# A maximum for each batch's keys, and batch 0's keys and queries projected among batch 1's MLP tiles

## The chip, the cores and the metric

One program on one core of one Trainium2 chip. Five engines of the core take part: TensorE (PE, with its weight loads as PEld), VectorE (DVE), ScalarE (ACT), GpSimd (POOL) and SyncE (SP), which issues most DMAs. The metric is the device time of one execution in microseconds (us); lower is better.

## What is computed

Two batches of 512 tokens with 128 features. Each batch first goes through a mixture of gated MLPs (a shared one and two chosen by a router), then through attention with random features over 16 heads of 64, a feed-forward layer and two layer norms, and then batch 0 through a second mixture of 8 experts.

```python
y = sum_over_chosen(w * gelu(x @ gate) * (x @ up) @ down) + shared(x)
q, k, v = y @ Wq, y @ Wk, y @ Wv
def feats(data, proj, is_query):
    dash = einsum('bnhd,md->bnhm', data * dn, proj)
    diag = sum(data ** 2, -1, keepdims=True) * dn * dn / 2
    mx = max(dash, -1) if is_query else max(dash)       # keys: one maximum over both batches
    return ratio * (exp(dash - diag - mx) + EPS_KERN)
kv  = einsum('bnhm,bnhd->bhmd', kf, v)
num = einsum('bnhm,bhmd->bnhd', qf, kv)
den = einsum('bnhm,bhm->bnh', qf, sum(kf, axis=1))
out1 = layernorm(y + (num / den) @ Wo)
x1 = x + layernorm(out1 + elu(out1 @ W1 + b1) @ W2 + b2)
out = x1 + moe(x1 @ c2 + bias)
```

## The kernel before

Four tables of steps, one for each of PE, ACT, DVE and POOL (`ORDER`, lines 76 to 109), set by hand or by a planner the order in which each engine issues its work; semaphores join the engines, so an engine that meets a step whose input is late waits with everything behind it. The numbers behind a name are tiles: `c_in 0-23` are the first halves of the MLPs, six passes (shared for each batch, then two chosen ones for batch 0, two for batch 1) of four tiles; `c_out` the second halves. A `c_in` tile is two products of three passes each (`mm3`, lines 710 to 714: a float32 product made of three products of rounded parts), evicted by a gelu on ACT and a multiplication on DVE (line 965). For the three passes each weight block is split into a rounded part (ACT, `w_split`) and a rest (POOL line 548, or DVE line 956 for the first gate block and the experts). Block 0 needs the second half of `shared_gate`, whose DMA the ACT queue issues (line 607).

The attention has these steps. `fold_vo` and `fold_m` multiply the weights of attention together. `y` and `y_tok` make the split and the transposed form of the MLP's output. `k_proj i` and `q_proj i` (i = token tile, 0 to 3 in batch 0, 4 to 7 in batch 1) project a tile, for each half of the heads a product for the squares (`pj`, evicted by ACT as `sq`) and one for the features (`dd`, evicted by DVE line 999 for keys, by ACT as `qf` for queries); DVE sums the squares (lines 1002, 1026) and POOL subtracts them (lines 560, 575). `k_max` finds the maximum of all 16 tiles' halves: a reduction on DVE (line 1007), a transpose on PE (line 809), a reduction on DVE (line 1010), a product with -1 on PE (line 812) and a copy on DVE (line 1013) into `nkmx`. `k_exp` (ACT) needs it for every tile. `k_sum` adds a batch's key features on POOL (line 569), `ks` sums them over the tokens on PE (line 829) into `ksB` (DVE line 1034). `g` is yT times the key features (line 822), `kvo` brings in the folded weights. `q_exp` is the exponential on ACT and the product with `ksB` on POOL (`prod`, line 581); `q_den` on DVE divides (lines 1045 to 1053), `q_tr` transposes on PE, `attn` multiplies. `x_bias` (lines 1017, 1018) adds two biases to x in SBUF. `attn_sum`, `ln_stat`, `ln_norm` (line 1090: four operations, SBUF to SBUF), `ln_out`, `w1`, `elu`, `w2`, `enc_sum` are the layer norms and the feed-forward layer. Steps `ln_norm` and `ln_stat` count 0 and 1 in batch 0, 2 and 3 in batch 1. `c2`, `f_in`, `f_out`, `f_sum` are the last mixture.

In the stretch that matters PE takes the steps in this order: all MLP tiles, `k_proj 0-7`, `k_max`, `q_proj 0-3`, `ks 0`, `g 0`, `q_proj 4`, `q_tr 0`, `kvo 0`, and so on. PSUM has 8 banks: 0 to 3 hold the MLP's gate and up products, 4 and 5 its outputs, 6 and 7 the folds; the projections run over banks 0 to 3.

Of the kernel before, what the change touches and what calls it, by code (L numbers as in the profile page):

```python
# [15 lines left out]
ALU = mybir.AluOpType  # L16
# [61 lines left out]
        c_in 0-1, c_out 0, c_in 2-3, c_out 1, c_in 4-6, c_out 2-6, c_in 7-8, c_out 7, c_in 9-10, fold_vo 0, c_out 8,  # L78
        fold_vo 1-3, c_in 11, c_out 9-10, c_in 12-13, c_out 11-12, c_in 14-15, c_out 13-14, c_in 16-19, fold_m 0-1,
        c_out 15-17, c_in 20, c_out 18, c_in 21-22, c_out 19-20, c_in 23, y_tok 0, c_out 21-23, k_proj 0-3, fold_m 2-3,  # L80
        k_proj 4-7, k_max 0, y_tok 1, k_max 1, q_proj 0-3, ks 0, g 0, q_proj 4, q_tr 0, kvo 0, q_tr 1, attn 0-1, q_tr 2,
        q_proj 5, q_tr 3, attn 2, ks 1, attn 3, g 1, ln_norm 0, w1 0-3, w2 0-3, q_proj 6-7, ln_norm 1, q_tr 4, c2 0,
        f_in 0, kvo 1, f_in 1-2, f_out 0-1, f_in 3-4, f_out 2, f_in 5, f_out 3, f_in 6-7, f_out 4, q_tr 5, attn 4,
        q_tr 6, f_in 8, f_out 5, f_in 9, f_out 6-7, f_in 10-11, f_out 8-9, q_tr 7, f_in 12-13, attn 5-7, f_out 10-13,
        f_in 14-15, ln_norm 2, f_in 16-17, w1 4-5, f_in 18, f_out 14-15, f_in 19-20, f_out 16, f_in 21, w1 6-7,
        f_out 17-20, f_in 22, w2 4, f_out 21, f_in 23, w2 5-7, f_in 24-25, f_out 22-24, f_in 26-27, f_out 25,
        f_in 28-29, f_out 26-27, f_in 30-31, ln_norm 3, f_out 28-31""",
    "scalar": """
        router 0, c_in 0, w_split 0-1, c_in 1-3, w_split 2-3, c_in 4-10, fold_vo 0-2, w_split 4, c_in 11, w_split 5-7,
        c_in 12-18, fold_vo 3, c_in 19, fold_m 0, w_split 8-10, y 0, w_split 11, c_in 20, w_split 12, c_in 21, fold_m 1,  # L90
        c_in 22-23, w_split 13, k_proj 0-1, y 1, k_proj 2-3, fold_m 2-3, k_proj 4-6, exp_table 0, k_proj 7, k_exp 0-1,
        q_proj 0, k_exp 2-3, q_proj 1-3, q_exp 0, k_exp 4-7, q_exp 1-3, g 0, q_proj 4, q_tr 0, kvo 0, q_tr 1-2,
        q_proj 5, q_tr 3, q_exp 4, g 1, w1 0-2, elu 0-1, w1 3, elu 2-3, q_proj 6, w_split 14, q_proj 7, w_split 15-17,
        q_exp 5-6, f_in 0, q_tr 4, f_in 1, w_split 18, f_in 2, w_split 19-20, f_in 3-4, kvo 1, f_in 5-7, q_exp 7,
        q_tr 5, f_in 8-11, q_tr 6-7, f_in 12-16, w_split 21, w1 4, f_in 17-18, w1 5, f_in 19, elu 4, f_in 20-21, w1 6-7,
        elu 5-7, f_in 22-31""",
    "vector": """
        router 0, x_split 0, route 0, c_in 0, w_split 0, c_in 1-2, x_split 1, c_in 3-21, c2_acc 0-1, fold_m 0, c_in 22,
        c2_acc 2-4, c_in 23, moe_coef 0, fold_m 1, y_tok 0, c2_acc 5-6, k_proj 0-3, fold_m 2-3, k_proj 4-7, k_max 0-2,
        y_tok 1, c2_acc 7, q_proj 0-3, ks 0, q_den 0-3, x_bias 0, attn_sum 0, q_proj 4, attn_sum 1, q_proj 5, ks 1,  # L100
        attn_sum 2-3, ln_stat 0, q_den 4, ln_norm 0, ln_out 0, w1 0-2, elu 0-1, w1 3, elu 2-3, enc_sum 0, ln_stat 1,
        q_proj 6, ln_norm 1, w_split 14, ln_out 1, w_split 15-16, c2 0, f_base 0, q_proj 7, q_den 5, w_split 17,
        f_sum 0, q_den 6, w_split 18-19, q_den 7, attn_sum 4, f_sum 1, attn_sum 5-7, ln_stat 2, w_split 20, ln_norm 2,
        f_sum 2, ln_out 2, w1 4-5, f_sum 3, elu 4, w1 6, elu 5, w1 7, elu 6-7, w_split 21, f_sum 4, enc_sum 1,
        ln_stat 3, ln_norm 3, f_coef 0-1, f_sum 5, f_coef 2, ln_out 3, f_coef 3, f_sum 6-7""",
    "gpsimd": """
# [1076 lines left out]
```

## Time and profile before

| what | us |
| --- | --- |
| time of 3 runs: median, lowest, highest | 241.6, 240.5, 242.62 |
| profiled execution: its own time | 242.07 |
| profiled execution: span from the first to the last instruction | 240.3 |
| TensorE busy in the span | 225.9 (94%) |
| VectorE, ScalarE, GpSimd busy | 155.7, 130.1, 98.1 |

The span and all rows below are of the profiled execution; 1.8 us of its time lie outside the span. A matmul's recorded end is modelled and overlaps the next one's start, so PE is read by starts and by its stated waits.

### The profile page before, as it was taken

How to read it: one execution, taken by the hardware profiler on the slowest of the kernel's cores; microseconds unless marked ns; L12 is line 12 of the kernel's file. 1: busy time of each engine (PE TensorE's matmuls, PEld its weight loads, DVE VectorE, ACT ScalarE, POOL GpSimd, SP SyncE). 2: the span in 40 equal slices, each digit the busy share in tenths (PEclk: the TensorE clock that was granted, in tenths of full speed). 3: DMA queues.
4: the chain of work that ended last, by engine and by line, in shares of the span. 5: the costliest groups of instructions: out<-in, count | busy, mean ns of one | idle time of the engine just before them, and what ended most of it. 6: DMA issues, size and time to landing. Idle time of an engine off the chain costs nothing.

```text
span 240.3 us, 3166 instructions
## 1 busy us (share of the span) xinstructions
PE 225.9 (94%) x1029; PEld 159.0 (66%) x1029; DVE 155.7 (65%) x314; ACT 130.1 (54%) x208; POOL 98.1 (41%) x74
## 2 busy tenths in 40 slices
PE   8999999999999996899989997977999999999995
PEld 5475776786678884574779643864767696548664
DVE  0751402323999895696999995799389628336655
ACT  2651353267336465999655315496578512698340
POOL 2240326009107778899995644050904005100100
PEclk9999999999999999999999999998899999999999
DMA  4399985101100000000620107300010101010002
GB/s 148 98 233 232 318 268 177 41 4 45 44 3 0 3 0 0 0 0 3 241 112 3 33 0 257 137 0 3 0 44 0 48 0 44 6 42 0 0 0 87
DMA packets 16960, 16.06 MB, mean 67 GB/s; under 512 B 1304, under 2 KB 13592, under 8 KB 16816
## 3 DMA queue, kind: packets, MB, share of 16 engines
q1 hardware_dynamic: 16368, 15.34, 21.7%
q10 hardware_dynamic: 576, 0.52, 0.7%
q8 instruction: 8, 0.13, 0.2%
q14 instruction: 8, 0.07, 0.1%
HBM read 15.32 MB, written 0.54 MB: 66 GB/s over the span
## 4 chain that ended last, share of the span: by engine, by line
PE 71%; DVE 14%; POOL 8%; issue 4%; DMA 2%; ACT 1%; SPq 0%; POOLq 0%; ACTq 0%
PE bank L712 11%; PE bank L714 11%; PE bank L713 11%; PE bank L914 10%; PE bank L753 9%; POOL qf L575 3%; PE bank L878 3%; PE bank L857 3%; PE bank L822 3%; PE bank L870 3%; PE bank L718 2%; DVE dpair L1045 2%; POOL kfs L569 2%; DMA lg<-in_cond 2%; PE bank L763 2%
## 5 line engine op out<-in xcount | busy, mean ns | idle before, releaser
L712 PE MATMUL bank<-xy,wring 128*128 128x512 f32 x76 | 40.1, 527 | 1.7 <-issue 1.7
L603 ACT ACTIVATE qf<-bank 128x512 f32<-128x512 f32 x40 | 23.9, 598 | 30.0 <-PE bank L714 27.1
L603 ACT ACTIVATE hs<-bank 128x512 f32<-128x512 f32 x32 | 19.0, 597 | 27.1 <-PE bank L714 24.3
L714 PE MATMUL bank<-xy,wring 128*128 128x512 f32 x76 | 30.1, 396 | 0.0
L713 PE MATMUL bank<-xy,wring 128*128 128x512 f32 x76 | 30.1, 395 | 0.0
L548 POOL TENSOR_TENSOR wring<-fbuf,wring 128x512 fp32r<-128x512 f32 x13 | 16.8, 1317 | 28.8 <-ACT wring L603 28.8
L965 DVE SCALAR_TENSOR_TENSOR hs<-bank,rt_w,qf 128x512 f32<-128x512 f32 x16 | 12.0, 750 | 25.6 <-PE bank L714 22.3
L712 PE MATMUL bank<-wring,xy 128*128 128x512 f32 x64 | 26.4, 412 | 1.9 <-ACT sq L603 1.2
L603 ACT ACTIVATE sq<-bank 128x512 f32<-128x512 f32 x32 | 19.1, 597 | 16.0 <-PE bank L714 14.0
L914 PE MATMUL bank<-hs,dring 128*128 128x512 f32 x56 | 26.5, 592 | 0.0
L714 PE MATMUL bank<-wring,xy 128*128 128x512 f32 x64 | 25.0, 391 | 0.0
L713 PE MATMUL bank<-wring,xy 128*128 128x512 f32 x64 | 25.0, 390 | 0.0
L597 POOL TENSOR_TENSOR rstd<-veps,nhalf 128x4 f32<-128x4 f32 x4 | 4.5, 1113 | 45.9 <-DVE veps L1081 45.9
L753 PE MATMUL bank<-hs,dring 128*128 128x512 f32 x48 | 22.7, 595 | 0.3 <-DVE hs L965 0.3
L581 POOL TENSOR_TENSOR prod<-qf,ksB 128x1024 f32<-128x1024 f32 x8 | 19.2, 2425 | 7.3 <-ACT qf L603 7.1
L712 PEld LDWEIGHTS bank<-xy,wring 128*128 128x128 f32 x76 | 14.3, 188 | 11.0 <-issue 8.2
L575 POOL TENSOR_TENSOR qf<-qf,qmd 128x512 f32<-128x512 f32 x16 | 16.5, 1049 | 12.0 <-DVE qmd L1028 12.0
L713 PEld LDWEIGHTS bank<-xy,wring 128*128 128x128 f32 x76 | 14.4, 189 | 7.4 <-issue 5.5
L560 POOL TENSOR_TENSOR kf<-kf,kdiag 128x1024 f32<-128x1024 f32 x8 | 15.1, 1910 | 4.0 <-DVE kdiag L1002 4.0
L714 PEld LDWEIGHTS bank<-xy,wring 128*128 128x128 f32 x76 | 14.4, 189 | 3.3
L712 PEld LDWEIGHTS bank<-wring,xy 128*128 128x128 f32 x64 | 12.0, 188 | 5.7 <-ACT sq L603 1.8
L857 PEld LDWEIGHTS bank<-kvo,fbuf 128*128 128x128 f32 x128 | 14.8, 192 | 1.2 <-issue 1.1
(137 smaller groups left out, 432.8 us busy)
## 6 DMA issues: line engine op xcount, KB each, us to landing
dring<-in_moe_w SPq DMA_DIRECT2D x8, 256.0 KB, 2.6
kf<-ce_scratch SPq DMA_DIRECT2D x1, 2048.0 KB, 7.3
kf<-in_moe_w SPq DMA_DIRECT2D x8, 256.0 KB, 4.2
fbuf<-in_skill_gate SPq DMA_DIRECT2D x4, 256.0 KB, 6.4
fbuf<-in_skill_up SPq DMA_DIRECT2D x4, 256.0 KB, 6.7
...
```

The lines of the kernel that those rows point to most:

```text
L548: g.tensor_tensor(block(key, 1), arrival(i)[0], block(key, 0).bitcast(F32), ALU.subtract).then_inc(s_w, 1)
L560: g.tensor_tensor(heads(kf[:, i, :]), heads(kf[:, i, :]), per_head(kdiag[:, i, :], H), ALU.subtract).then_inc(s_karg, 1)
L575: g.tensor_tensor(q, q, per_head(qmd[:, i, u * HH:(u + 1) * HH], HH), ALU.subtract).then_inc(s_qarg, 1)
L581: g.tensor_tensor(prod[:, i % 2, :], qf[:, i % 4, :], ksB[:, :], ALU.mult).then_inc(s_prod, 1)
L603: return nc.scalar.activation(out, in_, f, **k)
L712: mm(out, lhs(1), rhs(0), start=start, stop=False)
L713: mm(out, lhs(0), rhs(1), start=False, stop=False)
L714: return mm(out, lhs(0), rhs(0), start=False, stop=stop)
L753: mm(ybank[b][:, :], down[:, i % C * P:(i % C + 1) * P], hs[:, i % HBUF, :], start=(k is None and i % C == 0), stop=(i + 1 == last_down[b] ...
L857: ins = mm(bank[6 + i % 2][:, 0:P], qT[:, a, j * P:(j + 1) * P], kvo[:, a * P:(a + 1) * P], start=(a == 0), stop=(a == PAIRS - 1))
L914: mm(bank[2 + e % 2][:, :], w2e[:, c * P:(c + 1) * P], hs[:, i % HBUF, :], start=(c == 0), stop=(c == C - 1)).then_inc(s_y2, 1)
L965: v.scalar_tensor_tensor(out=hs[:, i % HBUF, :], in0=up[i % 2][:, :], scalar=1.0 if k is None else rt_w[:, b, k:k + 1], in1=gl[:, i % 2, : ...
```

## The change

The keys of each batch get a maximum of their own: `k_max` runs twice (steps 0 to 2 for batch 0, 3 to 5 for batch 1), each `k_exp` uses its batch's `nkmx`, and a common factor `kscale = exp(max of the batch - common maximum)` comes later: `k_all` on DVE takes the common value, `k_scale` on ACT the two factors, and they multiply `G` and `ksB`. For batch 0, ACT first copies G raw, and the new DVE step `g_scale` multiplies it in place, SBUF to SBUF; for batch 1 the factor is the scale of the ACT copy. Batch 0's keys and queries no longer need batch 1's output, so `k_proj 0-3` and `q_proj 0-3` stand among `c_in 18-23`; they use a ring of three side banks (6, 7, 4). Two weight blocks get room of their own (`wextra`), the loads of wk stand ahead of those of the last two MLPs, and the gelu's output moves from `qf` to `prod`. All four tables are new.

```diff
 ORDER = {
     "tensor": """
...
+        c_out 15, c_in 17-19, k_proj 0, c_out 16, k_proj 1, c_out 17, k_proj 2-3, c_in 20-21, fold_m 2, k_max 0,
+        fold_m 3, c_in 22, k_max 1, c_out 18, y_tok 0, c_in 23, c_out 19-21, q_proj 0-1, c_out 22-23, q_proj 2-3,
+        k_proj 4, y_tok 1, k_proj 5-7, g 0, k_max 2-3, ks 0, kvo 0, q_proj 4, q_tr 0, q_proj 5, q_tr 1, attn 0, q_tr 2,
...
+        def proj_bank(r, dd):
+
+            group, k = divmod(r, 2 * TPB)
+            n = 2 * k + dd
+            return bank[SIDE[n % 3]] if group < 2 else bank[n % 4] if group == 2 else bank[n % QRING]
...
                 elif name == "k_exp":
                     act.wait_ge(s_karg, i + 1)
-                    act.wait_ge(s_nkmx, 1)
-                    fn(kf[:, i, :], kf[:, i, :], ACT.Exp, bias=nkmx[:, :]).then_inc(s_kf, 1)
+                    b = i // TPB
+                    act.wait_ge(s_nkmx, b + 1)
+                    fn(kf[:, i, :], kf[:, i, :], ACT.Exp, bias=nkmx[:, b:b + 1]).then_inc(s_kf, 1)
+                elif name == "k_scale":
+
+                    act.wait_ge(s_nkall, 1)
+                    fn(kscale[:, :], nkmx[:, :], ACT.Exp, scale=-1.0, bias=nkall[:, :]).then_inc(s_ksc, 1)
...
                 elif name == "ks":
 
                     pe.wait_ge(s_kfs, (i + 1) * (TPB - 1))
-                    pe.wait_ge(*((s_qT, 2 * TPB) if i else (s_yk, B)))
+                    pe.wait_ge(*((s_qT, 2 * TPB) if i else (s_Graw, 2)))
...
+                elif name == "k_all":
+
+                    dve.wait_ge(s_nkmx, B)
+                    v.tensor_reduce(nkall[:, :], nkmx[:, :], AX_X, ALU.min).then_inc(s_nkall, 1)
+                elif name == "g_scale":
+
+                    dve.wait_ge(s_Graw, 2)
+                    dve.wait_ge(s_ksc, 1)
+                    dve.wait_ge(s_epsy, 1)
+                    for u in range(2):
+                        us = slice(u * HALF, (u + 1) * HALF)
+                        v.tensor_scalar(G[:, us], G[:, us], kscale[:, 0:1], epsy[:, 0:1], ALU.mult, ALU.add).then_inc(s_Gev, 1)
...
                         if i:
                             dve.wait_ge(s_prod, i * TPB)
-                        v.tensor_scalar(ksB[:, u * HALF:(u + 1) * HALF], ksbank[i][u][:, :], S * EPS_KERN, None, ALU.add).then_inc(s_ksev, 1)
+                        if i == 0 and u == 0:
+                            dve.wait_ge(s_ksc, 1)
+                        v.tensor_scalar(ksB[:, u * HALF:(u + 1) * HALF], ksbank[i][u][:, :], kscale[:, i:i + 1], S * EPS_KERN, ALU.mult,
+                                        ALU.add).then_inc(s_ksev, 1)
```

Three places where instructions have moved. First ACT at the start of the program. `rt_e` is the router's exponential, `qf` the gelu's output of the first MLP tiles, `wring<-fbuf` a weight block's rounded part (the first one is `w_split 0`). Before:

```order
L603 ACT_TABLE_LOAD
L603 ACTIVATE rt_e<-rt_e 128x16 [waits s_rts]
L603 ACT_TABLE_LOAD
L603 ACTIVATE qf<-bank 128x512 [waits s_gate]
L603 ACTIVATE wring<-fbuf 128x512 [waits d_g0,d_st0]
L603 ACTIVATE wring<-fbuf 128x512 [waits d_u0,d_st1]
L603 ACTIVATE qf<-bank 128x512 [waits s_gate]
```

The same place now; the gelu's output is called `prod` here:

```order
L652 ACT_TABLE_LOAD
L652 ACTIVATE warm<-ones 128x1 [waits s_const]
L652 ACTIVATE rt_e<-rt_e 128x16 [waits s_rts]
L652 ACTIVATE wring<-fbuf 128x512 [waits d_g0,d_st0]
L652 ACT_TABLE_LOAD
L652 ACTIVATE prod<-bank 128x512 [waits s_gate] x2
L652 ACTIVATE wring<-fbuf 128x512 [waits d_u0,d_st1]
```

`w_split 0`, which waits for the DMA semaphore d_st0, now stands ahead of the second table load and of both gelus; `w_split 1` stands behind them.

Second DVE between batch 0's last key and query reductions and the first `q_den`. `ksB` is the sum of the key features, `dpair<-prod` the first operation of `q_den 0`. Before:

```order
L1026 TENSOR_REDUCE qpair<-sq 128x8
L1028 TENSOR_REDUCE qmd<-qpair 128x8
L1034 TENSOR_SCALAR ksB<-bank 128x512 x2
L1039 TENSOR_REDUCE bank<-ksB 128x16
L1041 TENSOR_SCALAR dpair<-bank 128x64
L1045 TENSOR_REDUCE dpair<-prod 128x16
```

Now:

```order
L1045 COPY yk<-bank 128x512
L1038 SCALAR_TENSOR_TENSOR c2b<-tbuf,lg,c2b 128x128
L1063 TENSOR_REDUCE kmx<-kmaxp 128x1
L1066 TENSOR_REDUCE kmx<-bank 1x1
L1069 COPY nkmx<-bank 128x1
L1073 TENSOR_REDUCE nkall<-nkmx 128x1
L1081 TENSOR_SCALAR G<-G,kscale,epsy 128x512 x2
L1105 TENSOR_SCALAR ksB<-bank,kscale 128x512 x2
L1111 TENSOR_REDUCE bank<-ksB 128x16
L1113 TENSOR_SCALAR dpair<-bank 128x64
L1117 TENSOR_REDUCE dpair<-prod 128x16
```

The maximum of batch 1, the common value and the scaling of G now stand ahead of `ksB`, and with it of every `q_den`.

Third POOL around the second layer norm of batch 0. `rstd<-veps` is `ln_stat`, `qf<-qf,qmd` the subtraction of `q_proj` (two for each tile), `prod<-qf,ksB` the product of `q_exp`. Before:

```order
L594 TENSOR_TENSOR kfs<-kfs 128x512
L597 TENSOR_TENSOR rstd<-veps,nhalf 128x4
L575 TENSOR_TENSOR qf<-qf,qmd 128x512 x4
L581 TENSOR_TENSOR prod<-qf,ksB 128x1024 x3
L597 TENSOR_TENSOR rstd<-veps,nhalf 128x4
```

Now:

```order
L643 TENSOR_TENSOR kfs<-kfs 128x512
L646 TENSOR_TENSOR rstd<-veps,nhalf 128x4
L624 TENSOR_TENSOR qf<-qf,qmd 128x512 x2
L630 TENSOR_TENSOR prod<-qf,ksB 128x1024 x2
L624 TENSOR_TENSOR qf<-qf,qmd 128x512 x2
L630 TENSOR_TENSOR prod<-qf,ksB 128x1024
L646 TENSOR_TENSOR rstd<-veps,nhalf 128x4
```

The products of tiles 5 and 6 now stand directly behind tile 6's two subtractions, ahead of those of tile 7.

## Rows read from the trace of the kernel before

**Rows 1.** The page: busy time of each engine, share of the span, instructions
```profile
PE 225.9 (94%) x1029; PEld 159.0 (66%) x1029; DVE 155.7 (65%) x314; ACT 130.1 (54%) x208; POOL 98.1 (41%) x74
```

**Rows 2.** Busy time by stretches: PE, PEld, DVE, ACT, POOL, clock, DMA share, GB/s
```profile
90.00:100.00 10.00, 7.04 (x31) 4.70 (x30) 6.18 (x18) 7.05 (x10) 8.12 (x5) 1.00 0.00 0
...
160.00:170.00 10.00, 6.93 (x50) 5.02 (x49) 8.65 (x16) 7.01 (x11) 2.94 (x4) 0.83 0.01 2
```

**Rows 3.** Timeline of ACT at the start: start, duration, line, operation, idle before
```profile
6.15 1.28 ACT L603 ACT_TABLE_LOAD   x1
...
7.94 1.14 ACT L603 ACTIVATE wring<-fbuf 128x512 fp32r<-128x512 f32 x2
```

**Rows 4.** The issue and the landing of the second half of shared_gate
```profile
1.67 0.45 ACTq L607 DMA_DIRECT2D fbuf<-in_shared_gate  x1
...
fbuf<-in_shared_gate ACTq DMA_DIRECT2D x1, 128.0 KB, 6.0
```

**Rows 5.** Timelines of DVE, POOL and PE up to 11.1 us
```profile
8.28 0.69 DVE L965 SCALAR_TENSOR_TENSOR hs<-bank,qf 128x512 f32<-128x512 f32 x1
...
9.16 1.55 POOL L548 TENSOR_TENSOR wring<-fbuf,wring 128x512 fp32r<-128x512 f32 x1 [7.14 <-ACT wring L603]
...
11.09 0.39 PE L713 MATMUL bank<-xy,wring 128*128 128x512 f32 x1
```

**Rows 6.** Timelines of PE and DVE from the last key projection to 100.5 us
```profile
92.13 0.27 PE L809 MATMUL bank<-ident,kmx 128*1 128x128 f32 x1 [1.47 <-DVE kmx L1007]
...
93.21 0.16 DVE L1013 COPY nkmx<-bank 128x1 f32<-128x1 f32 x1 [0.49 <-PE bank L812]
...
95.48 0.50 PE L712 MATMUL bank<-wring,xy 128*128 128x512 f32 x1 [0.72 <-POOL wring L548]
...
100.41 0.50 PE L712 MATMUL bank<-wring,xy 128*128 128x512 f32 x1 [1.18 <-ACT sq L603]
```

**Rows 7.** Timelines of PE and DVE, from ks 0 to g 1
```profile
106.66 1.88 PE L829 MATMUL bank<-kfs,ones 128*128 128x512 f32 x4
108.38 7.03 PE L822 MATMUL bank<-kf,yk 128*128 128x512 f32 x16
...
109.22 1.28 DVE L1034 TENSOR_SCALAR ksB<-bank 128x512 f32<-128x512 f32 x2
...
114.19 1.22 DVE L1045 TENSOR_REDUCE dpair<-prod 128x16 f32<-128x1024 f32 x1 [2.17 <-POOL prod L581]
...
117.10 1.21 DVE L1045 TENSOR_REDUCE dpair<-prod 128x16 f32<-128x1024 f32 x1
...
130.10 1.03 PE L718 MATMUL bank<-ident,qf 128*128 128x128 f32 x8
...
137.19 7.10 PE L822 MATMUL bank<-kf,yk 128*128 128x512 f32 x16 [0.40 <-DVE ksB L1034]
```

**Rows 8.** Timeline of POOL and DVE around x_bias
```profile
123.67 4.88 POOL L569 TENSOR_TENSOR kfs<-kfs,kf 128x1024 f32<-128x1024 f32 x2
...
125.80 0.52 DVE L1017 TENSOR_SCALAR xT<-xT,vec 128x512 f32<-128x512 f32 x1
126.24 2.60 DVE L1018 TENSOR_SCALAR xT<-xT,vec 128x512 f32<-128x512 f32 x1
```

**Rows 9.** Timelines of DVE, ACT, POOL and PE around batch 0's two ln_norm steps
```profile
143.04 1.11 DVE L1090 TENSOR_SCALAR tbuf<-tbuf,mv,rstd 128x128 f32<-128x128 f32 x4
...
157.97 0.63 ACT L603 ACTIVATE wring<-kf 128x512 fp32r<-128x512 f32 x1
...
159.65 1.84 DVE L1090 TENSOR_SCALAR tbuf<-tbuf,mv,rstd 128x128 f32<-128x128 f32 x4
159.78 1.11 POOL L575 TENSOR_TENSOR qf<-qf,qmd 128x512 f32<-128x512 f32 x1 [0.34 <-DVE qmd L1028]
...
165.84 0.61 PE L712 MATMUL bank<-xy,wring 128*128 128x512 f32 x1 [1.68 <-issue]
```

**Rows 10.** Groups of POOL by line: busy time and mean ns of one
```profile
L581 POOL TENSOR_TENSOR prod<-qf,ksB 128x1024 f32<-128x1024 f32 x8 | 19.2, 2425 | 7.3 <-ACT qf L603 7.1 <-issue 0.2
```

More of the change, by code:

```diff
@@ L77 @@
     "tensor": """
[L78 to L87, printed above, removed]
@@ L88 @@
-    "scalar": """
[L89 to L96, printed above, removed]
@@ L97 @@
-    "vector": """
[L98 to L105, printed above, removed]
+        c_in 0-1, c_out 0, c_in 2-5, c_out 1-4, c_in 6-8, c_out 5-6, c_in 9-10, fold_vo 0-1, c_out 7-8, c_in 11,
@@ new lines @@
+    "vector": """
+        router 0, x_split 0, route 0, w_split 0, c_in 0-1, x_split 1, c_in 2-11, c2_acc 0-1, c_in 12, moe_coef 0,
+        c_in 13-15, x_bias 0, c_in 16-17, fold_m 0-1, c2_acc 2, c_in 18, k_proj 0, c_in 19, k_proj 1-3, k_max 0,
+        c_in 20, c2_acc 3, c_in 21, k_max 1-2, fold_m 2, c2_acc 4-6, y_tok 0, c_in 22-23, fold_m 3, q_proj 0-3,
+        k_proj 4-7, y_tok 1, c2_acc 7, k_max 3-5, k_all 0, g_scale 0, ks 0, q_den 0-2, q_proj 4, q_den 3, attn_sum 0,
+        q_proj 5, attn_sum 1, ks 1, attn_sum 2-3, ln_stat 0, q_den 4, ln_norm 0, ln_out 0, w1 0-2, elu 0-1, w1 3,
+        elu 2-3, enc_sum 0, ln_stat 1, q_proj 6, ln_norm 1, w_split 14, ln_out 1, c2 0, q_den 5-6, f_base 0,
+        w_split 15-17, q_proj 7, f_sum 0-1, attn_sum 4, q_den 7, f_sum 2, attn_sum 5, w_split 18-20, attn_sum 6-7,
+        ln_stat 2, ln_norm 2, ln_out 2, w1 4, f_sum 3, w_split 21, w1 5-6, elu 4-5, w1 7, f_sum 4, elu 6-7, f_sum 5,
+        enc_sum 1, ln_stat 3, ln_norm 3, f_coef 0-1, ln_out 3, f_coef 2-3, f_sum 6-7""",
@@ L374, in block @@
         def block(key, half):
-            return wring[:, blocks.index(key) % RING, half, :]
+            place = places[blocks.index(key)]
+            return wring[:, place, half, :] if place < RING else wextra[:, place - RING, half, :]
         def freed(key):
-            n = blocks.index(key) - RING
-            if n < 0:
-                return None
-            kind, q = blocks[n]
+            n = blocks.index(key)
+            before = [m for m in range(n) if places[m] == places[n]]
+            if not before:
+                return (s_vo, H // 4) if places[n] >= RING else None
+            kind, q = blocks[before[-1]]
             if kind in ("gate", "up"):
@@ L786, in _ @@
                     for u in range(2):
[L787 removed]
+                        r = turn(q, i, u)
                         if i == 0:
```

216 lines of the change are left out of this document (132 added, 84 removed).

## The prediction

> **What bounds the kernel now.** I read the busy times first, then the stretches of 10 us, then PE's waits, and last the timelines of all engines where PE waits. PE is busy for 225.9 of 240.3 us [rows 1]; the change leaves out none of its large products, so all it can win are the 14.4 us in which PE stands still, and all it can lose are new ones. The stretches show where they lie: 3.0 us in the ten that hold the key maximum and 3.1 us in the ten that end with the first expert tile, where the granted clock also falls to 0.83 on average [rows 2]. Elsewhere, from 10 to 90 us and from 170 us to the last sum, PE hardly waits, so a delay put into either stretch reaches the end whole unless a later wait swallows it. DVE is busy for 65% of the span but sets the pace of the attention, where its `q_den` steps follow each other every 2.9 us [rows 7].
>
> **What the change removes: the waits around the key maximum.** PE waits 1.47 us for the reduction ahead of the transpose, 0.72 us for the last weight split, and 1.18 us for squares that ACT had queued behind key exponentials [rows 6]: 3.4 us as listed. Matmul ends are modelled some 0.16 us late, so measured from start to start it is 3.9. Now batch 0's maximum falls among MLP tiles, and batch 1's behind `g 0`, whose 7.0 us [rows 7] cover the reduction that it waits for. With 0.3 us for the small products, some 4.2 us go. Bounds: 2 us, if the new ring of three banks makes short waits of its own, and 4.7 us. I take 4.2: following the new order tile by tile, a projected half takes PE two products and DVE two operations of about equal length, and the MLP tiles and second halves between them let DVE catch up; the ring needs only the eviction of the half before.
>
> **What it adds at the start.** ACT's first `w_split` now stands ahead of the table load for the gelu. It waits for the second half of `shared_gate`, issued at 1.67 us and landed 6.0 us later, at 7.67 [rows 4]. Before, the table load ran from 6.15 to 7.43, in the shadow of PE's first products, and the two splits came at 7.94, 0.57 us each [rows 3]. Now: split 7.7 to 8.3, table load to 9.6, first gelu 2.1 us later than before. DVE's first multiplication, at 8.28 before [rows 5], cannot start before 10.2, and `c_out 0` starts 1.9 us later. The second split on ACT follows both gelus, some 11.2 instead of 9.1; the POOL split behind it takes 1.55 us [rows 5] and ends at 12.8; before, PE's third tile took its second product from about 10.9 (its second pass is at 11.09 [rows 5]). I take +2.1 us. Bounds: 0, if the landing came before 6.15, which the row excludes by 1.5 us; 2.6, if PE falls further behind. What is late next is again that split.
>
> **From the key stage to g 1.** Before, `ks 0` started at 106.66 [rows 7]. With +2.1 and -4.2, PE starts `g 0` at that point's new place, 104.6, and ends it at 111.5. Only then do the serial steps run: transpose, reduction, product and copy (1.08 us from the transpose's start to the copy's start [rows 6]), 0.16 for the copy, about 0.25 for `k_all` (a reduction as small), about 0.3 for `k_scale` with its hand-overs, 0.6 to 1.3 for the two `g_scale` operations (an in-place tensor_scalar of this size took 0.52 [rows 8], an eviction 0.64 [rows 7]), and 1.28 for `ksB` [rows 7]. That is 3.7 to 4.4; I take 4.1: `ksB` at 115.6 instead of 110.5. In this time PE has only `ks 0` to do, and DVE nothing else. The first POOL product takes 2.4 us [rows 10], so `q_den 0` starts at 118.0 instead of 114.19 [rows 7]. Then `q_den 0` to `2` (3 x 2.9), `q_proj 4` (2.8: four reductions and two small ones, as from 129.5 us before) and `q_den 3` (2.9) end at 132.4. `q_tr 3` needs that. Before, from `q_tr 3` (130.10) to `g 1` (137.19) passed 7.1 us [rows 7], 0.9 of it waits; so `g 1` starts at 132.4 + 6.2 = 138.6, +1.4. `x_bias`, 3.0 us of DVE from 125.80 to 128.84 [rows 8], is gone from this chain, as it now runs among MLP tiles where DVE has room; without that the shift would be over +4. I take +1.6 at the layer norm, with -1 to +4 as bounds for the shift up to here.
>
> **The second layer norm of batch 0.** Four operations of `ln_norm` took 1.11 us with POOL idle, but 1.84 us when one POOL subtraction (159.78 to 160.89) ran beside them [rows 9]. Of the two `x_bias` operations, the first ended 0.2 us behind the end of the first of two POOL additions (123.67 plus half of 4.88 is 126.11), and the second, 2.60 instead of 0.52, ended at 128.84, just behind the second addition's end at 128.55 [rows 8]. So DVE operations of this kind wait for the whole POOL instruction, and between two POOL instructions one gets through. Before, POOL had nothing behind that subtraction until 167.6. Now the products of tiles 5 and 6 stand there. The exponential of tile 5 is ready in time: ACT has its split at 157.97 for 0.63 [rows 9], then 1.05 of exponential, 159.7, against 160.9. Tile 6's exponential ends near 162.7, against 163.4. So, in times of the trace before, the second `ln_norm` operation runs at 160.9, the third behind the first product (2.4 us [rows 10]) at 163.5, the fourth behind the second near 166. It ended at 161.5 before: +4.4. Bounds: 0, if DVE's queued operations get through together, and +4.9, twice 2.43. I take 4.4, since in the row of `x_bias` POOL was let in each time. From there to `f_in 0` (165.84 before [rows 9]) everything is a chain on DVE and PE, and the split of the second expert block is put behind it, so nothing hides it.
>
> The Trainium skill, page "SBUF — State Buffer", section "Who interferes with whom", says that VectorE in a mode that uses both ports and GpSimd take the shared ports for a whole instruction and that the one which comes later is fully blocked. The trace agrees: 2.60 us against 0.52 [rows 8]. By its wording, that whoever issues first gets the ports, either outcome for the third operation is possible, as it and POOL's product are issued within about 0.1 us; one product waited for instead of two would make the sum 245.9.
>
> **The rest.** From `f_in 0` on, the order of `f_in`, `f_out` and batch 1's attention differs, but PE was nearly gapless there and stays so; two table loads less on ACT (about 1.3 us each) are off the path. I cost it at 0, -0.5 to +1.5, as two new waits for a gelu behind `elu` steps are possible.
>
> **Sum.** +1.6 + 4.4 = +6.0 on the profiled execution's own 242.07: 248.1. The median of the runs lies 0.5 below that execution, so I predict 247.6.
>
> **The rivals.**
> - One product only: DVE's third operation slips in behind the second, and the fourth waits for one product. +1.6 + 2.2: 245.9 against the profiled time, 245.4 against the median. For it: both sides are ready at nearly the same moment. Against: `x_bias`.
> - The ports don't matter: 241.6 + 1.6 = 243.2. For it: `ln_norm`'s operations are short (0.28 us); or tile 5's exponential is late and POOL's queue empty.
> - Faster: the key stage decides. The start costs nothing since the split's data lies ready earlier than the row says, and DVE leaves the `g` chain early because the scaling steps overlap `ks 0`. Then -4.2 from the waits comes through, and up to 0.5 from the rest: 237 to 239. It decides from the point where `ksB` is ready before 111; the 4.1 us of serial steps behind `g 0` speak against it. If only the start is free, and the ports too, the sum is 1.6 - 2.1 = -0.5: 241.1.
> - More waits: three side banks hold PE up for 0.3 us in each of the eight tiles, or the longer standstill ahead of `f_in 0` keeps the clock at its lower level (1.2 GHz) for 2 us more. +2 to +3: 250.
>
> **Chances.** Two products 0.38, one product 0.18, ports without effect 0.17, start also free 0.07, faster 0.07, more waits 0.13. About 1% is what a measurement of this kernel can tell from no change, here 239.2 to 244.0. So slower 0.69, same 0.24, faster 0.07. The range for 8 in 10 runs from 241.0 to 250.5; the likeliest case alone has 246.5 to 248.8.
>
> **What would show it.** Right: the first gelu near 9.6 us and PE's third tile some 2 us late; no wait over 0.7 us between 15 and 100 us; `g 0` from about 104.6; DVE idle during it and `ksB` near 115.6; `ln_norm 1` taking 5 to 6.5 us with POOL's line 630 beside it, and `f_in 0` near 172. Wrong: a first gelu near 7.5; PE waits for side banks; an `ln_norm 1` of 1 to 2 us, by which the time would be near that of before.

## The result and the profile after

The changed kernel takes 250.01 us (median of 6 runs, 247.72 to 252.82) against 240.91 for the kernel before. The ratio, 1.0324 with the interval 1.0282 to 1.0366, leaves out the two slowest runs, of which the profiled one (251.57 us) is one; the other four have a median of 248.74, which is 3.2% or 7.8 us more than before. The forecast was 247.6, with 241.0 to 250.5 as the range; the direction holds, and the loss is 7.8 us, or 9.1 with all six runs, where 6 were summed up. The profiled execution has a span of 249.7 us against 240.3. The executions differ mainly in how long TensorE's clock was low: its mean over the span was 0.993 in the run of 247.72 us, 0.973 in the profiled one and 0.966 in that of 252.82.

The page of the kernel after, busy times by engine; they answer to [rows 1]:

```profile
PE 229.8 (92%) x1032; PEld 161.4 (65%) x1032; DVE 159.6 (64%) x320; ACT 127.8 (51%) x207; POOL 98.1 (39%) x74
```

PE is busy for 4 us more than before with almost the same instructions. That points to a slower clock, and the granted clock in the stretches of the kernel after shows where it was slow (PE, PEld, DVE, ACT, POOL, clock, DMA share, GB/s), against [rows 2]:

```profile
90.00:100.00 10.00, 10.00 (x48) 8.21 (x47) 8.13 (x20) 8.42 (x15) 8.50 (x7) 1.00 0.00 0
110.00:120.00 10.00, 8.27 (x50) 4.44 (x48) 5.07 (x11) 6.28 (x8) 6.49 (x4) 1.00 0.51 210
160.00:170.00 10.00, 4.79 (x21) 3.43 (x20) 9.76 (x17) 7.36 (x11) 7.79 (x5) 0.93 0.00 0
170.00:180.00 10.00, 8.32 (x49) 5.86 (x48) 6.61 (x10) 1.57 (x3) 0.00 (x0) 0.56 0.01 2
```

From 90 to 100 us PE no longer waits at all, where it stood still for 3.0 us before: the waits around the key maximum are gone. From 110 to 120, where the serial steps behind `g 0` run, it stands still for 1.7 us. From 160 to 170 it stands still for 5.2 us instead of 3.1, and behind that the clock is at 0.56 on average. Timelines of ACT, DVE and PE at the start, against [rows 3] and [rows 5]:

```profile
7.56 0.63 ACT L652 ACTIVATE wring<-fbuf 128x512 fp32r<-128x512 f32 x1 [1.38 <-DMA fbuf<-in_shared_gate]
8.21 1.28 ACT L652 ACT_TABLE_LOAD   x1
9.50 1.09 ACT L652 ACTIVATE prod<-bank 128x512 f32<-128x512 f32 x2
...
10.97 1.42 PE L812 MATMUL bank<-hs,dring 128*128 128x512 f32 x2 [2.21 <-DVE hs L1018]
...
13.47 0.63 PE L771 MATMUL bank<-xy,wring 128*128 128x512 f32 x1
...
15.35 0.39 PE L773 MATMUL bank<-xy,wring 128*128 128x512 f32 x1
```

The split waits for its DMA, the table load stands behind it, the first gelu comes at 9.50 (forecast 9.6) and `c_out 0` at 10.97 (forecast 11.0). What was not forecast is below: behind its wait of 2.21 us PE's passes last 0.63 us instead of 0.39 until 15 us. The clock was granted at 0.50 from 12 to 15 us, that is 1.2 GHz. Of the four profiles with the new start this is the only one that shows it. Timelines of PE and DVE around batch 1's key maximum, against [rows 6] and [rows 7]:

```profile
106.61 7.03 PE L875 MATMUL bank<-kf,yk 128*128 128x512 f32 x16
113.47 0.27 PE L860 MATMUL bank<-ident,kmx 128*1 128x128 f32 x1
...
110.56 0.15 DVE L1063 TENSOR_REDUCE kmx<-kmaxp 128x1 f32<-128x8 f32 x1
113.78 0.28 DVE L1066 TENSOR_REDUCE kmx<-bank 1x1 f32<-1x128 f32 x1 [3.08 <-PE bank L860]
...
115.30 1.00 DVE L1081 TENSOR_SCALAR G<-G,kscale,epsy 128x512 f32<-128x512 f32 x2 [0.42 <-ACT kscale L652]
116.22 1.40 DVE L1105 TENSOR_SCALAR ksB<-bank,kscale 128x512 f32<-128x512 f32 x2
...
120.17 1.22 DVE L1117 TENSOR_REDUCE dpair<-prod 128x16 f32<-128x1024 f32 x1 [1.03 <-POOL prod L630]
```

The maximum of the partitions is ready at 110.71, but its transpose stands behind `g 0` on PE and comes at 113.47; DVE waits 3.08 us for it. `ksB` is ready at 117.62, 4.15 us behind the end of `g 0`. Last, timelines of DVE, POOL and PE around batch 0's second layer norm, against [rows 9]. The second and third line, from narrower stretches, show the last two of the four operations by themselves:

```profile
163.35 5.94 DVE L1162 TENSOR_SCALAR tbuf<-tbuf,mv,rstd 128x128 f32<-128x128 f32 x4
...
164.61 2.39 DVE L1162 TENSOR_SCALAR tbuf<-tbuf,mv,rstd 128x128 f32<-128x128 f32 x1
...
166.92 2.37 DVE L1162 TENSOR_SCALAR tbuf<-tbuf,mv,rstd 128x128 f32<-128x128 f32 x1
...
163.49 1.11 POOL L624 TENSOR_TENSOR qf<-qf,qmd 128x512 f32<-128x512 f32 x1 [0.34 <-DVE qmd L1097]
164.56 4.64 POOL L630 TENSOR_TENSOR prod<-qf,ksB 128x1024 f32<-128x1024 f32 x2
...
169.35 1.11 PE L777 MATMUL bank<-ident,tbuf 128*128 128x128 f32 x4 [4.61 <-DVE tbuf L1162]
170.25 1.92 PE L777 MATMUL bank<-ident,qf 128*128 128x128 f32 x8
171.96 1.91 PE L937 MATMUL bank<-yT,c2b 128*128 128x512 f32 x2
175.55 0.76 PE L771 MATMUL bank<-xy,wring 128*128 128x512 f32 x1 [1.68 <-issue]
```

Four small operations take 5.94 us beside one subtraction and two products on POOL, and end where the second product ends. The products start at 164.56 and 166.87; the third and the fourth operation start 0.05 us behind one each and last as long as it does. `f_in 0` starts at 175.55 instead of 165.84. Of these 9.7 us, 3.7 were there when `ln_norm 1` began, 4.1 are its own length, and 1.9 arise between its end and `f_in 0`, where eight transposes take 1.92 us instead of the 1.04 that they take at full clock (first experiment).

### The profile page after: what moved, and what is told of

It is laid out like the page before. It is cut to its first block, busy times and chain, and to the rows that moved or that the text cites. A ratio compares the mean times of both kernels' runs of the same rounds, so it can differ in the third digit from the quotient of the medians.

```text
span 249.7 us, 3165 instructions
## 1 busy us (share of the span) xinstructions
PE 229.8 (92%) x1032; PEld 161.4 (65%) x1032; DVE 159.6 (64%) x320; ACT 127.8 (51%) x207; POOL 98.1 (39%) x74
## 4 chain that ended last, share of the span: by engine, by line
PE 81%; DVE 10%; issue 2%; DMA 2%; ACT 2%; POOL 1%; ACTq 0%; DVEq 0%; POOLq 0%
PE bank L771 12%; PE bank L773 12%; PE bank L772 12%; PE bank L967 10%; PE bank L812 9%; PE bank L875 5%; PE bank L910 5%; PE bank L777 4%; PE bank L931 3%; PE bank L923 3%; DVE tbuf L1162 2%; DMA fbuf<-in_shared_gate 2%; PE bank L822 2%; DVE dpair L1117 1%; PE bank L829 1%
## 5 line engine op out<-in xcount | busy, mean ns | idle before, releaser
L771 PE MATMUL bank<-xy,wring 128*128 128x512 f32 x68 | 36.1, 531 | 1.7 <-issue 1.7
L597 POOL TENSOR_TENSOR wring<-fbuf,wring 128x512 fp32r<-128x512 f32 x11 | 15.3, 1405 | 42.5 <-ACT wring L652 42.5
L771 PE MATMUL bank<-wring,xy 128*128 128x512 f32 x64 | 27.3, 427 | 1.5 <-ACT qf L652 0.7
L652 ACT ACTIVATE prod<-bank 128x512 f32<-128x512 f32 x24 | 14.2, 596 | 27.1 <-PE bank L773 25.6
L773 PE MATMUL bank<-xy,wring 128*128 128x512 f32 x68 | 27.4, 403 | 0.0
L772 PE MATMUL bank<-xy,wring 128*128 128x512 f32 x68 | 27.4, 402 | 0.0
L967 PE MATMUL bank<-hs,dring 128*128 128x512 f32 x56 | 26.8, 592 | 0.0
L812 PE MATMUL bank<-hs,dring 128*128 128x512 f32 x48 | 23.5, 609 | 2.2 <-DVE hs L1018 2.2
L1018 DVE SCALAR_TENSOR_TENSOR hs<-bank,rt_w,prod 128x512 f32<-128x512 f32 x16 | 12.0, 749 | 20.8 <-PE bank L773 14.1
L773 PE MATMUL bank<-wring,xy 128*128 128x512 f32 x64 | 25.1, 392 | 0.0
L772 PE MATMUL bank<-wring,xy 128*128 128x512 f32 x64 | 25.0, 390 | 0.0
L624 POOL TENSOR_TENSOR qf<-qf,qmd 128x512 f32<-128x512 f32 x16 | 16.6, 1049 | 18.4 <-DVE qmd L1097 18.4
L771 PEld LDWEIGHTS bank<-xy,wring 128*128 128x128 f32 x68 | 13.2, 194 | 10.0 <-issue 8.2
L772 PEld LDWEIGHTS bank<-xy,wring 128*128 128x128 f32 x68 | 13.4, 197 | 6.3 <-issue 4.6
L910 PE MATMUL bank<-kvo,fbuf 128*128 128x128 f32 x128 | 15.4, 275 | 0.0
```

The source lines that it names most:

```text
L597: g.tensor_tensor(block(key, 1), arrival(i)[0], block(key, 0).bitcast(F32), ALU.subtract).then_inc(s_w, 1)
L624: g.tensor_tensor(q, q, per_head(qmd[:, i, u * HH:(u + 1) * HH], HH), ALU.subtract).then_inc(s_qarg, 1)
L652: return nc.scalar.activation(out, in_, f, **k)
L771: mm(out, lhs(1), rhs(0), start=start, stop=False)
L772: mm(out, lhs(0), rhs(1), start=False, stop=False)
L773: return mm(out, lhs(0), rhs(0), start=False, stop=stop)
```

## The experiments

Theories at the outset: the new start costs some 2 us and the low clock behind it more; the two products beside `ln_norm 1` cost 4.1 us and the low clock behind them 1.9; the steps behind `g 0` cost about what the removed waits give. The rivals are in the expectations.

**The products later.** The changed kernel, with one wait on POOL:

```diff
                 elif name == "q_exp":
+                    if i == 5:
+                        pool.wait_ge(s_wv, 2)
```

> The changed kernel, with one wait more on POOL: the product of tile 5 waits for VectorE's split of the first expert block, which stands right behind ln_norm 1, so both products run behind ln_norm 1 instead of beside it; the same work is done. Theory (ln_norm 1 waits for two whole POOL products, and the standstill lowers the clock): ln_norm 1 takes 1.5 to 1.9 us instead of 5.94, f_in 0 starts 4 to 6 us sooner than at 175.55, and the time falls from 250.0 to between 244 and 246. Rival (ln_norm 1 is late for another reason, such as rstd, or the lateness is made up later): the time stays within 1% of 250, or rises by 1 to 2 us since the products and what follows them on VectorE come later.

242.71 us, ratio to the kernel before 1.0058 (1.0028 to 1.0088) where the changed kernel had 1.0324: 6.4 us less, a little more than expected. Timelines of DVE, POOL and PE of this run:

```profile
161.94 1.84 DVE L1164 TENSOR_SCALAR tbuf<-tbuf,mv,rstd 128x128 f32<-128x128 f32 x4
...
164.46 4.68 POOL L632 TENSOR_TENSOR prod<-qf,ksB 128x1024 f32<-128x1024 f32 x2 [1.27 <-DVE wring L1011]
...
164.33 1.04 PE L779 MATMUL bank<-ident,qf 128*128 128x128 f32 x8
...
168.14 0.47 PE L773 MATMUL bank<-xy,wring 128*128 128x512 f32 x1 [1.68 <-issue]
```

`ln_norm 1` is back at 1.84 us, the clock stays at 1.00, and `f_in 0` comes at 168.14, 7.4 us sooner: 4.1 from `ln_norm 1`, 1.9 behind it, and 1.4 that this execution had won at the start, where the clock happened to stay up. From `f_in 0` to the last group of matmuls passed 66.4 us, against 67.8 in the changed kernel: 1.4 us more of low clock (the profile of the kernel before has 68.0, as its clock was low there too). So the rival falls, and the clock is worth more than the theory had it.

**One product only.** The same wait, but at `i == 6`, so that the product of tile 5 stays beside `ln_norm 1`.

> The changed kernel, where only the second of the two products (tile 6) waits for ln_norm 1 and the split behind it; the product of tile 5 may still run beside ln_norm 1; the same work is done. Theory (each product that runs beside ln_norm 1 is waited for once): ln_norm 1 takes 3.3 to 3.9 us, half of the gain of holding back both, 2 to 3 us, so 247 to 248. Rival 1 (the loss comes from any product beside it, not from their number): ln_norm 1 stays near 5.9 and the time near 250. Rival 2 (with one product the four operations get through ahead of it): ln_norm 1 near 1.8 us and the time as with both held back.

246.63 us (ratio 1.021, 1.0126 to 1.0294), slightly below the expected 247 to 248. Timelines of DVE and POOL of this run:

```profile
161.53 3.89 DVE L1164 TENSOR_SCALAR tbuf<-tbuf,mv,rstd 128x128 f32<-128x128 f32 x4
...
162.74 2.34 POOL L632 TENSOR_TENSOR prod<-qf,ksB 128x1024 f32<-128x1024 f32 x1
```

1.84, 3.89 and 5.94 us with none, one and two products: each adds 2.05, about its own 2.34 less the 0.28 of one operation. Both rivals fall. When both queues are full, one DVE operation gets through between two POOL instructions, not all of them, as the two lines of 2.39 and 2.37 us above show one by one. The Trainium skill, page "SBUF — State Buffer", section "Who interferes with whom", says of the ports that the two engines share that the one which issues first holds them for its whole instruction and the other is fully blocked; the traces agree, with an operation of 0.34 us lasting 2.39 beside a product.

**A filler for the clock.** The changed kernel, with five products on PE ahead of the transposes of `ln_norm 1`, which write over their results:

```diff
                 elif name == "ln_norm":
+                    if i == 1:
+                        for n in range(5):
+                            mm(bank[6][:, :], ones[:, :], w1[:, :], start=True, stop=True)
                     pe.wait_ge(s_n, i + 1)
```

> The changed kernel with five products more on TensorE, whose results are written over by the transposes of ln_norm 1 right behind them (the output's computation is unchanged); they stand in the place where TensorE waits 4.6 us for ln_norm 1 on VectorE. Theory (3.3 of the lost microseconds are the clock, which falls to 1.2 GHz behind that standstill): ln_norm 1 still takes 5.9 us, but the granted clock stays at 1.00 from 168 to 180 us, f_in 0 starts 1.9 us and the end comes 3.3 us sooner, so 246 to 247.5. Rival (the steps behind ln_norm 1 are slow for another reason): the time stays near 250, or rises by up to 1 us if the products last longer than the wait.

247.36 us (ratio 1.0258, 1.0186 to 1.033), against 1.0324 (1.0282 to 1.0366) for the changed kernel: less, as expected, but the intervals overlap, and the proof lies in the clock. Timelines of PE and DVE of this run, then a stretch (columns as above):

```profile
163.09 4.45 PE L916 MATMUL bank<-w,ones 128*128 128x512 f32 x10
...
172.16 0.47 PE L771 MATMUL bank<-xy,wring 128*128 128x512 f32 x1 [1.68 <-issue]
...
161.85 5.95 DVE L1165 TENSOR_SCALAR tbuf<-tbuf,mv,rstd 128x128 f32<-128x128 f32 x4
```

```profile
170.00:180.00 10.00, 8.32 (x54) 5.44 (x53) 9.24 (x15) 4.85 (x10) 0.00 (x0) 1.00 0.01 2
```

`ln_norm 1` is as long as ever, but the clock stays at 1.00, and the last matmuls follow `f_in 0` after 66.4 us again. Three of this kernel's four runs had a mean clock of 1.00 and took 246.9 to 247.8 us; none of the changed kernel's six had. This run's `g 0` started within 0.1 us of that of the first experiment (105.09 and 105.18), so the two differ by the ports alone: `f_in 0` at 172.16 and 168.14, 4.0 us. That gives the size of both parts in these executions: ports 4.0 to 4.1, and the clock behind them 3.3 against a clock of 1.00 (1.9 ahead of `f_in 0`, 1.4 after it). The profile of the run with the old start alone, told next, shows the same 1.9 and 1.3. That the low clock comes from PE's standstill, not from `ln_norm 1` as such, is shown: the work that fills the standstill keeps the clock up.

**The old start, alone and with the late products.** The changed kernel with the first gelu ahead of `w_split 0` on ACT, and the first multiplication ahead of its split on DVE:

```diff
     "scalar": """
-        exp_table 0, router 0, w_split 0, c_in 0-1, w_split 1, c_in 2-4, w_split 2-3, c_in 5-9, ...
+        exp_table 0, router 0, c_in 0, w_split 0-1, c_in 1-4, w_split 2-3, c_in 5-9, ...
     "vector": """
-        router 0, x_split 0, route 0, w_split 0, c_in 0-1, x_split 1, c_in 2-11, ...
+        router 0, x_split 0, route 0, c_in 0, w_split 0, c_in 1, x_split 1, c_in 2-11, ...
```

> The changed kernel with the old order at the start on ACT (first gelu ahead of w_split 0) and on DVE (first multiplication ahead of its split); the same work is done. Theory (the wait for the second half of shared_gate ahead of the table load costs 2.1 us, and TensorE's low clock behind it another 1.2): the first gelu at 7.4 us instead of 9.5, no granted clock of 0.50 from 12 to 15 us, and the time falls by 2 to 3.3 us, to 246.7 to 248. Rival (the shift is swallowed later, since VectorE sets the pace between g 0 and g 1): the time falls by less than 1 us, with the first key steps earlier but g 1 where it was.

> The two edits of the runs before together, the late products and the old start; the same work is done. Theory (the two losses lie on one path and add): the time falls by 6 to 8.5 us, to 241.5 to 244, so the changed key stage alone is worth between +0.5 and +3 us against the kernel before (240.9). Rival (the start's shift is swallowed behind g 0): no more than the late products alone give, 244 to 246.

Alone: 248.35 us (ratio 1.027, 1.0211 to 1.0328), by the ratios 1.3 less than the changed kernel, where 2 to 3.3 were expected. With the late products: 241.98 (1.0016, 0.9983 to 1.005), 0.7 less than those alone, and not to be told from the kernel before. In both pairs the intervals overlap, so the size is read from the traces. The first fold on PE in the first experiment and in the run with both, timelines of PE:

```profile
29.66 2.05 PE L824 MATMUL bank<-kf 64*128 64x128 f32 x16
```

```profile
28.98 2.05 PE L824 MATMUL bank<-kf 64*128 64x128 f32 x16
...
138.98 3.60 PE L877 MATMUL bank<-kf,yk 128*128 128x512 f32 x8
```

`c_out 0` starts at 10.69 to 11.13 us in the four profiles with the new start, and at 8.93 to 10.54 in six with the old one (four of them told below); the means differ by 1.3. The first fold follows `c_out 0` after 18.4 to 18.7 us in nine of these ten, so PE gives nothing of it back; in the profiled execution of the changed kernel it follows after 20.1, with the low clock another 1.6. So the start costs some 1.3 us, where 2.1 was forecast; this is rough, as executions with the same start differ by up to 1.6. The shift is not swallowed: from `g 0` to `g 1` pass 34.5 us in the changed kernel and in all five edited forms of it so far. In the kernel before `c_out 0` stands here:

```profile
9.12 1.10 PE L753 MATMUL bank<-hs,dring 128*128 128x512 f32 x2 [0.31 <-DVE hs L965]
```

From there to `g 1` at 137.19 [rows 7] pass 128.1 us; in the five edited runs 128.4 to 128.8, as 138.98 less 10.54 in the run with both edits. So between the start and the layer norms the change costs 0.4 to 0.7 us, where -2.1 from the prediction's +1.6 had left -0.5.

**x_bias back.** The run with both edits, and `x_bias` on DVE again behind `q_den 3`.

> The kernel with the late products and the old start, and with x_bias on VectorE moved back from among the MLP tiles to behind q_den 3; the same work is done. Theory (VectorE is the chain from g 0 to g 1, and x_bias off it is what keeps the key stage from costing more): x_bias takes 1 to 3 us, more where POOL's additions run beside it, g 1 starts 1 to 3 us later, and the time rises from 242.0 to 243 to 245. Rival (VectorE has room behind q_den 3, as attn_sum waits for TensorE anyway): the time stays within 0.5 us of 242.

242.76 us (ratio 1.007, 1.0042 to 1.0097), 0.8 more by the medians and 1.3 by the ratios, a little under the expected range. Timelines of DVE and PE:

```profile
131.40 1.27 DVE L1087 TENSOR_SCALAR xT<-xT,vec 128x512 f32<-128x512 f32 x1
132.59 1.26 DVE L1088 TENSOR_SCALAR xT<-xT,vec 128x512 f32<-128x512 f32 x1
...
134.19 2.02 PE L912 MATMUL bank<-kvo,fbuf 128*128 128x128 f32 x16 [1.39 <-DVE tbuf L1135]
```

`attn_sum` comes later and PE waits 1.39 us for it; `g 1` follows `g 0` after 36.1 us instead of 34.5. The place of `x_bias` is worth 1.6 us at `g 1`, not the 3 us that its length suggested: the two operations take 2.5 us here, and PE comes to the product that waits for `attn_sum` some 1 us later than `attn_sum` was done before.

**The same two things in the kernel before.** First the products brought beside `ln_norm 1`, then `x_bias` moved off:

```diff
     "gpsimd": """
-        ... ln_stat 1, q_proj 6-7, q_exp 5-7, ln_stat 2, ...
+        ... ln_stat 1, q_proj 6, q_exp 5-6, q_proj 7, q_exp 7, ln_stat 2, ...
     "scalar": """
-        ... q_proj 6, w_split 14, q_proj 7, w_split 15-17, q_exp 5-6, f_in 0, ...
+        ... q_proj 6, w_split 14, q_exp 5, q_proj 7, w_split 15-17, q_exp 6, f_in 0, ...
```

> The kernel before with one thing of the changed one: on POOL the products of tiles 5 and 6 stand ahead of tile 7's subtractions, and on ACT the exponential of tile 5 ahead of the projection of tile 7; the same work is done. Theory (the products beside ln_norm 1 and the clock behind them make up the whole loss): ln_norm 1 takes 5.9 us instead of 1.84, the granted clock is 0.50 behind it, and the time rises by 6 to 8 us, to 247.5 to 249.5. Rival (in the order of before the products come too late to meet ln_norm 1, or the wait is covered): within 1 us of 241.5.

244.50 us (ratio 1.0125, 1.0058 to 1.0192): slower, by half of what was expected. Timelines of DVE, POOL and ACT:

```profile
159.65 3.90 DVE L1090 TENSOR_SCALAR tbuf<-tbuf,mv,rstd 128x128 f32<-128x128 f32 x4
...
164.27 2.36 POOL L581 TENSOR_TENSOR prod<-qf,ksB 128x1024 f32<-128x1024 f32 x1 [1.06 <-ACT qf L603]
...
163.14 1.05 ACT L603 ACTIVATE qf<-qf 128x1024 f32<-128x1024 f32 x1
```

Here tile 6's exponential stood behind three weight splits on ACT and came late, so only one product met `ln_norm 1`: 3.90 us, as with one product above. The cause holds on the other kernel too; the expectation had overlooked ACT's order.

> The kernel before with x_bias on VectorE moved from behind q_den 3 to among the MLP tiles, as the changed kernel has it; the same work is done. Theory (x_bias's 3.0 us lie on the chain to g 1): g 1 starts 2 to 3 us sooner and the time falls to 238.5 to 239.5. Rival (TensorE or the key sums on POOL set g 1 just behind): the time falls by less than 1 us.

```diff
     "vector": """
-        router 0, x_split 0, route 0, c_in 0, w_split 0, c_in 1-2, x_split 1, c_in 3-21, ...
+        router 0, x_split 0, route 0, c_in 0, w_split 0, c_in 1-2, x_split 1, c_in 3-15, x_bias 0, c_in 16-21, ...
-        ... q_den 0-3, x_bias 0, attn_sum 0, ...
+        ... q_den 0-3, attn_sum 0, ...
```

239.57 us, ratio 0.9937 (0.991 to 0.9964): faster than both kernels, though `g 1` moved by only 0.7 us, and followed `g 0` after 27.9 us instead of 28.8:

```profile
130.34 1.03 PE L718 MATMUL bank<-ident,qf 128*128 128x128 f32 x8
...
136.50 5.75 PE L822 MATMUL bank<-kf,yk 128*128 128x512 f32 x13
```

`q_tr 3` stands at 130.34, no sooner than in [rows 7]; only the waits behind it went. Neither theory nor rival has it right: 0.7 at `g 1` and 1.5 at the end. The rest is the clock: in the profile of the kernel before it stood at 0.57 from 166 to 170 us, in this run at 1.00, and the last matmuls follow `f_in 0` after 66.5 us instead of 68.0. The runs tell the two apart: with a mean clock of 1.00 seven of ten took 239.4 to 239.7 us, and eight of nineteen of the kernel before 240.5 to 240.7. So at the same clock the edit is worth 1.2 us (0.9 when it was run again, last below), and the rest is that more of its runs kept the clock up. Whether the edit does that, or only these executions did, is not settled.

**The serial steps taken from behind g 0.** On top of the run with both edits: the steps of batch 1's maximum and `ks 0` between the halves of `g 0`, and G scaled by ACT:

```diff
     for u in range(2):
         ... (eight passes of g 0)
+        if i == 0 and u == 0:
+            nc.tensor.transpose(bank[4][0:1, 0:P], kmx1[:, 1:2], ident[:, :]).then_inc(s_kmt, 1)
+            mm(ksbank[0][0][:, :], ones[:, :], kfs[:, 0:HALF], start=True, stop=True).then_inc(s_ks, 1)
+            mm(bank[4][:, P:P + 1], minus[0:1, :], kmx[0:1, 1:2], start=True, stop=True).then_inc(s_kmb, 1)
+            mm(ksbank[0][1][:, :], ones[:, :], kfs[:, HALF:HD], start=True, stop=True).then_inc(s_ks, 1)
```

> The run with the late products and the old start, with the serial steps taken from behind g 0: batch 1's maximum is made on TensorE and VectorE between the two halves of g 0, ks 0 runs there too (in banks 5 and 1), ACT scales G as it evicts it, so the step g_scale is gone, and c2_acc 7 moves ahead of y_tok 0; the output's computation is the same. Theory (4.1 us of serial steps behind g 0 stand on the path to g 1): ksB is ready some 3.5 to 4.5 us sooner against the start of g 0, g 1 follows g 0's start in 30 to 31.5 us instead of 34.5, and the time falls from 242.0 to 238 to 239.5, below the kernel before. Rival (TensorE, POOL's products or its key sums set g 1 just behind): g 1 follows in 33 us or more and the time stays above 241.

240.45 us (ratio 0.9975, 0.9946 to 1.0005), between the theory's range and the rival's. Timelines of DVE and PE:

```profile
109.22 1.41 DVE L1115 TENSOR_SCALAR ksB<-bank,kscale 128x512 f32<-128x512 f32 x2 [0.43 <-ACT kscale L654]
...
113.44 1.22 DVE L1127 TENSOR_REDUCE dpair<-prod 128x16 f32<-128x1024 f32 x1 [1.29 <-POOL prod L632]
...
119.28 0.50 PE L771 MATMUL bank<-wring,xy 128*128 128x512 f32 x1 [1.29 <-ACT sq L654]
...
137.30 4.89 PE L875 MATMUL bank<-kf,yk 128*128 128x512 f32 x11
```

`q_den 0` starts 9.9 us behind the start of `g 0` (103.53) instead of 13.6, so the steps are gone as meant; but `g 1` follows after 33.8 us instead of 34.5. The rival is right that something else is late just behind: PE's listed waits between `g 0` and `g 1` fall only from 4.0 to 3.4 us, and the longest is now 1.29 us for squares from ACT, which the rival had not named. Two runs tried to remove it. In the first, two of the three key exponentials that stood ahead of those squares on ACT moved behind them; in the second, DVE's sums of `q_proj 4` also moved ahead of `q_den 2`:

```diff
     "scalar": """
-        ... g 0, q_exp 3, k_exp 5-7, kvo 0, q_proj 4, q_tr 0, q_proj 5, ...
+        ... g 0, q_exp 3, k_exp 5, kvo 0, q_proj 4, k_exp 6, q_tr 0, k_exp 7, q_proj 5, ...
     "vector": """
-        ... ks 0, q_den 0-2, q_proj 4, q_den 3, attn_sum 0, ...
+        ... ks 0, q_den 0-1, q_proj 4, q_den 2-3, attn_sum 0, ...
```

> The run with the split g 0, with ACT's order changed behind it: of batch 1's key exponentials 5 to 7 only the first stays ahead of the evictions of kvo 0 and q_proj 4, the other two follow between those and q_tr 0; the same work is done. Theory (what stands on the path behind the serial steps is ACT, whose three exponentials hold up the squares of q_proj 4): TensorE's waits of 1.29 and 0.75 us behind kvo 0 go, g 1 follows g 0's start in 31.8 to 32.8 us instead of 33.8, and the time falls from 240.4 to 238.5 to 239.8. Rival (the key sums on POOL or q_den on VectorE are late just behind): g 1 no sooner, 240 to 241.

> The run with ACT's new order, and on VectorE the reductions of q_proj 4 moved from behind q_den 2 to ahead of it; the same work is done. Theory (the wait for squares is VectorE's, not ACT's: ACT may write the squares of q_proj 5's second half only after VectorE has summed those of q_proj 4, which stood behind q_den 2): TensorE's wait of 2.15 us at q_proj 5 goes, the clock stays at 1.00 from 120 to 130 us, g 1 follows g 0's start in 31.5 to 33.3 us instead of 35.8, and the time falls from 241.3 to 238.2 to 239.5. Rival (q_den 2 and 3, now 2.8 us later, are late for q_tr 2 and 3): g 1 follows in 34 us or more and the time stays above 240.5.

241.33 us (1.0016, 0.9984 to 1.0047) and 241.27 (0.9981, 0.9953 to 1.001): no gain from either, and `g 1` follows `g 0` after 35.8 us in both, 2.0 longer than before the two moves. Timelines of PE, DVE and ACT of the second run:

```profile
125.31 0.80 PE L771 MATMUL bank<-wring,xy 128*128 128x512 f32 x1 [2.15 <-ACT sq L654]
126.75 1.91 PE L777 MATMUL bank<-ident,qf 128*128 128x128 f32 x8
...
123.48 0.17 DVE L1107 TENSOR_REDUCE qmd<-qpair 128x8 f32<-128x16 f32 x1
...
123.59 1.17 ACT L654 ACTIVATE kf<-kf,nkmx 128x1024 f32<-128x1024 f32 x1
124.63 0.62 ACT L654 ACTIVATE sq<-bank 128x512 f32<-128x512 f32 x1
```

The first move only passed the wait on, from `q_proj 4` to `q_proj 5`, and made it longer (2.15 us, the same in both runs), with low clock behind it: the transposes at 126.75 take 1.91 us. The theory of the second, that DVE's sums hold up the squares, fell: the sums are done by 123.65, and the squares follow the exponential on ACT at 124.63 without a gap. It was ACT's own queue both times.

> The kernel before with x_bias among the MLP tiles once more, beside the run above on one chip: 0.6% under the kernel before, as measured the first time (239.5). If the run above is the better version, it lies below this one by 0.5 us or more; if its longer way only makes up for what it adds, the two are within 0.5 us.

239.85 us, ratio 0.994 (0.9909 to 0.9971), 1.4 below the run beside it: the small edit of the kernel before is the best version found. By the medians none of the repaired forms of the change reaches it; only the intervals of the split `g 0` alone (0.9946 to 1.0005) and of the run beside it overlap with its own.

## Why the prediction missed part of the loss

- **Start, +2.1.** In the profiled execution the first gelu, DVE's first multiplication and `c_out 0` came within 0.1 us of the forecast, and `c_out 0` 1.85 us later than before. Over all profiles with either start the difference is 1.3 us, so the term was mis-sized. Low clock added 1.6 in the profiled execution alone, which the sum did not have.
- **Removed waits, -4.2.** They are gone, and the ring of three banks holds nothing up. From `c_out 0` to `g 0` pass 93.9 to 94.3 us in the five edited runs above, against 97.5 from `c_out 0` to `ks 0` before: the removed waits gave 3.2 to 3.6 us, inside the bounds of 2 and 4.7. `g 0` started at 106.61 instead of 104.6 by that and by the low clock at the start.
- **Serial steps behind g 0, 4.1.** 4.15 measured, and the chain behind them came as forecast: `q_den 0` 13.6 us behind the start of `g 0` (13.4 forecast), `g 1` 34.5 (34.0 forecast). The +1.6 at `g 1` was +3.9 in the profiled execution, the upper bound being +4: 1.85 from the start, 1.6 from the low clock behind it, 0.5 from the rest. The reason given for it, that `x_bias` off the chain saves 3.0 us, was too large: 1.6 in the changed kernel, 0.9 in the kernel before.
- **Second layer norm, +4.4.** 4.1, by the mechanism as forecast, with both products; the port and the alternation are shown by none, one and two products.
- **From ln_norm 1 to f_in 0 and the rest, 0.** This is the step that failed. It took the steps behind the longer standstill at their old speed; they ran at 1.2 GHz and took 1.9 us more up to `f_in 0`. Behind it low clock cost 1.4 us against a clock of 1.00, but the profiled execution of the kernel before, from which the sum sets out, had lost as much there (68.0 us from `f_in 0` to the last matmuls against 67.8), so for that part the 0 held. Low clock stood among the rivals, with 2 us and a chance of 0.13 shared with another cause, as an alternative to the ports; in fact it follows from them.
- **The sum.** For the two profiled executions the parts add up to the 9.4 us between their spans: 1.85 for the start, 1.6 for the low clock behind it, 0.5 from there to `g 1`, -0.2 to `ln_norm 1`, 4.1 for it, 1.9 behind it, and -0.3 from `f_in 0` on. Low clock, 1.6 and 1.9, is what the forecast of 6.0 lacked. Other executions had more or less of it (mean clock 0.966 to 0.993). Three of the six runs lie above the range's upper end of 250.5, so that the median of 250.01 lies inside is in part luck.
- **The rivals.** One product only, ports without effect, the free start and the faster case are excluded by the traces. The forecast median of 247.6 was 2.4 us below that of all six runs, 1.1 below that of the four.
